# A graph layer with experts on one core: VectorE takes over the low part of the third expert weight, ScalarE the gating of output rows

## The chip, the cores and the metric

The kernel runs on one core of a Trainium2 chip. The metric is the device time of one execution in microseconds (us). The program is compiled once; the same inputs are used in every run.

## The reference, cut to what matters

A graph layer and a linear attention are followed by a feed-forward layer of 8 experts, and only that last layer is touched here. Each of 6250 nodes (256 columns) picks its two best experts; their outputs are weighted by gates and added.

```python
probs = softmax(flat @ router_w.T)
topk_probs, topk_idx = top_k(probs, 2)
gates = scatter(topk_probs / (sum(topk_probs) + 1e-9), topk_idx)
h = silu(flat @ w1[e].T) * (flat @ w3[e].T)
y = h @ w2[e].T
out = sum over e of gates[:, e] * y[:, e]
```

## The kernel before, in words

Five stages run one after the other: projection and mixing, the edges, routing (it writes each chosen row, with its gate, into a region of its expert in HBM), the experts, and a last stage that adds the two outputs of each node. The function `experts` is the fourth stage, from about 1660 to 2480 us of the span.

It works in blocks of 256 rows (`BLK`), all of one expert. There are 54 blocks in this run, two to a turn of the loop (`b` is 0 or 1). Each block loads its 256 rows (`xr`, 258 KB) and the three weights of its expert anew (684 KB each): index 0 is w1, index 1 is w3, index 2 is w2, the **third weight**, laid out as 114 partitions of 1536 numbers. TensorE runs all products in fp32r with both factors split into a high part (`w_high`, a rounded copy that ScalarE writes, L1744) and a low part (`w_low`, whole minus high): three products replace one (L1787 to L1789).

Of each weight there is a single whole buffer, `w_whole[j]`, and two buffers each of high and low. So SyncE may only load `w_whole[j]` for the next block when the low part of the present one has been computed. SyncE issues in a fixed order per block: `xr`, w1, w3, w2, each after its own wait:

```python
for j, wT in enumerate((w1T, w3T, w2T)):
    sp.wait_ge(w_low_ok[j], s)
    hold(sp)
    sp.dma_start(w_whole[j][:, :, :], ...).then_inc(w_in[j], 16)
```

The hidden units go in three groups, g = 0, 1, 2. For each group TensorE computes both hidden products (`hidden`, into the banks `ffn_h1a` and `ffn_h3a`, or b); ScalarE applies Silu (`ffn_s`, L1766); VectorE multiplies (`ffn_h`, L1684); ScalarE rounds the result (`ffn_h_high`, L1769); VectorE subtracts (`ffn_h_low`, L1689); and TensorE runs the output products (`outputs`, into `ffn_ya` and `ffn_yb`). TensorE's order in a block is: hidden of g=0, outputs of g=2 of the block before, hidden of g=1, outputs of g=0, the transposes of the next block's rows, hidden of g=2, outputs of g=1. `outputs` of g=0 waits for the block's low third weight too:

```python
pe.wait_ge(h_low_ok[g], 2 * i + b + 1)
if g == 0:
    pe.wait_ge(w_low_ok[2], 2 * i + b + 1)
```

Each engine's order is written out by hand. ScalarE, after each group, rounds one weight of the **next** block: w1 after g=0, w3 after g=1, w2 after g=2 (`high_weights(*after, g)`). So the third weight's high part is the last thing it does in a block, and the Silu of the next block's g=0 stands behind it. VectorE subtracts the low parts of w1 and w3 of the next block at the end of its g=0 and g=1 (`low_weights`, L1648), and in g=0, between `ffn_h` and `ffn_h_low`, it multiplies the finished rows of the block before by their gates (`gated_rows`, L1668: two TENSOR_SCALAR from the banks `ffn_ya`, `ffn_yb` into `ffn_y`). GpSimd computes the low part of the third weight (`low_output_weights`, L1578), then waits for the gated rows and issues two indirect stores of 128 rows each (L1592) to `expert_outputs`.

Of the kernel before, what the change touches and what calls it, by code (L numbers as in the profile page):

```python
# [1493 lines left out]
def experts(nc, sent_d, counts, w1T, w3T, w2T, ident, zeros, y_d):  # L1494
# [7 lines left out]
    with ExitStack() as ctx:  # L1502
# [66 lines left out]
        def _(pool):  # L1569
# [5 lines left out]
            def low_output_weights(i, b):  # L1575

                pool.wait_ge(w_high_ok[2], 2 * i + b + 1)
                pool.tensor_tensor(w_low[2][:, b, :, :], w_whole[2][:, :, :], w_high[2][:, b, :, :].bitcast(F32),  # L1578
                                   ALU.subtract).then_inc(w_low_ok[2], 1)

            low_output_weights(0, 0)
            filled, last_turn = filled_turns(pool)

            @turns_until(pool, filled, TURNS)
            def _(i):
                for b in range(2):
                    low_output_weights(*following(i, b))
                    pool.wait_ge(y_ok[b], TB * i + TB)
                    hold(pool)
                    for tt in range(TB):  # L1590

                        pool.indirect_dma_start(y_d, bass.IndirectOffsetOnAxis(tags[:, b, tt, 0:1].bitcast(I32), 0),  # L1592
                                                y[:, b, tt, :], None, bounds_check=2 * NODES - 1, oob_is_err=False).then_inc(stored[b], 16)
# [5 lines left out]
        def _(dve):  # L1599
# [63 lines left out]
            def gated_rows(i, b):  # L1663
                dve.wait_ge(stored[b], 16 * TB * i)
                dve.wait_ge(used[2], 2 * i + b + 1)
                dve.wait_ge(tags_ok[b], i + 1)
                for tt in range(TB):
                    dve.tensor_scalar(y[:, b, tt, :], py[tt][:, 0:DIM], tags[:, b, tt, 1:2], None, ALU.mult).then_inc(y_ok[b], 1)  # L1668

# [6 lines left out]
            def _(i):  # L1676
                for b in range(2):
                    s, before, after = 2 * i + b, preceding(i, b), following(i, b)
                    for g in range(3):
# [6 lines left out]
                        if g == 0 and exists(*before):  # L1686
                            gated_rows(*before)
                        dve.wait_ge(h_high_ok[g], s + 1)
                        dve.tensor_tensor(h_low[:, g, :, :], h[:, :, :], h_high[:, g, :, :].bitcast(F32), ALU.subtract).then_inc(h_low_ok[g], 1)  # L1689

                        if g == 1:
                            low_rows(*after)
# [4 lines left out]
            gated_rows(last_turn, 1)  # L1697
# [36 lines left out]
        def _(act):  # L1734
# [17 lines left out]

            high_rows(0, 0)
# [6 lines left out]
            def _(i):  # L1760
                for b in range(2):
                    s, after = 2 * i + b, following(i, b)
                    for g in range(3):
# [5 lines left out]
                        act.activation(h_high[:, g, :, :], h[:, :, :], ACT.Copy).then_inc(h_high_ok[g], 1)  # L1769
                        if g == 1:  # L1770
                            high_rows(*after)
                        high_weights(*after, g)

# [156 lines left out]
```

## Time and profile before

| what | us |
|---|---|
| three runs, median | 2551.39 |
| lowest and highest | 2550.1 and 2552.38 |
| the profiled execution's own time | 2551.4 |
| its span, first to last instruction | 2549.8 |
| granted TensorE clock, mean over the span | 0.850 of 2.4 GHz |

The profile is of one execution. Times in rows are in us from the span's start; a row of the timeline is start, duration, engine, line, operation, output<-input, shapes, and in brackets the idle time of the engine just before and what ended it. SPq is SyncE's queue of loads. Durations of neighbours on one engine overlap a little, since each ends only when its last write is through. The chain that ended last reaches back only some 58 us, into the last stage, so it says nothing of the experts.

### The profile page before, as it was taken

How to read it: one execution, taken by the hardware profiler on the slowest of the kernel's cores; microseconds unless marked ns; L12 is line 12 of the kernel's file. 1: busy time of each engine (PE TensorE's matmuls, PEld its weight loads, DVE VectorE, ACT ScalarE, POOL GpSimd, SP SyncE). 2: the span in 40 equal slices, each digit the busy share in tenths (PEclk: the TensorE clock that was granted, in tenths of full speed). 3: DMA queues.
4: the chain of work that ended last, by engine and by line, in shares of the span. 5: the costliest groups of instructions: out<-in, count | busy, mean ns of one | idle time of the engine just before them, and what ended most of it. 6: DMA issues, size and time to landing. Idle time of an engine off the chain costs nothing. (4 is left out here: it accounts for less than half of the span.)

```text
span 2549.8 us, 47003 instructions
## 1 busy us (share of the span) xinstructions
PE 2019.2 (79%) x12040; PEld 1701.2 (67%) x12040; DVE 1740.2 (68%) x4374; ACT 1027.6 (40%) x2164; POOL 1297.5 (51%) x1295
## 2 busy tenths in 40 slices
PE   5999588989899999998978810079999999999960
PEld 4888366666666666666657700078899899899960
DVE  4888577777777777787758841146666666666654
ACT  3555233333333333333324422045555555555540
POOL 1333367777777777777732237424434434434430
PEclk8999778887887888888877755589999999999985
DMA  6222367666666666666644412255565565565558
GB/s 192 87 91 87 116 179 197 194 195 191 193 196 194 189 193 194 193 197 195 194 125 143 143 48 104 84 173 180 167 183 180 170 183 177 172 187 175 174 164 301
DMA packets 245484, 427.01 MB, mean 167 GB/s; under 512 B 47460, under 2 KB 157910, under 8 KB 245328
## 3 DMA queue, kind: packets, MB, share of 16 engines
q1 hardware_dynamic: 184996, 264.18, 34.1%
q0 software_dynamic: 54016, 156.13, 21.6%
q10 hardware_dynamic: 6444, 6.40, 0.7%
q8 instruction: 9, 0.15, 0.0%
q14 instruction: 19, 0.16, 0.0%
HBM read 355.22 MB, written 73.02 MB: 168 GB/s over the span
## 5 line engine op out<-in xcount | busy, mean ns | idle before, releaser
L612 POOL DMA_INDIRECT edge_G<-node_table,edge_idx x784 | 749.6, 956 | 245.2 <-issue 229.9
L887 PE MATMUL edge_O<-edge_G,edge_oh 128*128 128x264 f32 x1568 | 477.7, 468 | 0.0
L1578 POOL TENSOR_TENSOR ffn_w_low<-ffn_w_whole,ffn_w_high 114x1536 fp32r<-114x1536 f32 x55 | 192.2, 3495 | 491.5 <-ACT ffn_w_high L1744 491.5
L887 PEld LDWEIGHTS edge_O<-edge_G,edge_oh 128*128 128x128 f32 x1568 | 357.3, 235 | 76.8 <-issue 0.5
L851 PE MATMUL edge_R<-edge_erw,edge_oht 128*128 128x32 f32 x1582 | 225.3, 299 | 85.5 <-ACT edge_oht L785 85.3
L851 PEld LDWEIGHTS edge_R<-edge_erw,edge_oht 128*128 128x128 f32 x1582 | 217.3, 219 | 107.8 <-issue 73.4
L812 ACT ACTIVATE edge_W<-edge_q 128x56 f32<-128x56 f32 x112 | 24.8, 221 | 610.1 <-DVE edge_q L717 610.1
L1744 ACT ACTIVATE ffn_w_high<-ffn_w_whole 128x1368 fp32r<-128x1368 f32 x165 | 228.8, 1387 | 95.0 <-DMA ffn_w_whole<-in_w2T 92.1
L1689 DVE TENSOR_TENSOR ffn_h_low<-ffn_h,ffn_h_high 114x512 fp32r<-114x512 f32 x162 | 187.9, 1160 | 76.1 <-ACT ffn_h_high L1769 76.1
L732 DVE TENSOR_TENSOR edge_G<-edge_G,edge_W 128x1792 f32<-128x1792 f32 x112 | 225.5, 2013 | 0.2 <-ACT edge_W L812 0.2
L1769 ACT ACTIVATE ffn_h_high<-ffn_h 114x512 fp32r<-114x512 f32 x162 | 102.4, 632 | 226.9 <-DVE ffn_h L1684 226.9
L1648 DVE TENSOR_TENSOR ffn_w_low<-ffn_w_whole,ffn_w_high 128x1368 fp32r<-128x1368 f32 x110 | 173.5, 1577 | 27.1 <-ACT ffn_w_high L1744 27.1
L1782 PE MATMUL ffn_Ta<-ident,ffn_xr 128*128 128x128 f32 x112 | 17.7, 282 | 176.4 <-DMA ffn_xr<-rows_by_expert 176.4
L1787 PE MATMUL ffn_ya<-ffn_w_high,ffn_h_high 114*128 114x256 f32 x324 | 95.3, 294 | 66.5 <-DVE ffn_h_low L1689 66.5
L1592 POOL DMA_INDIRECT expert_outputs<-ffn_y,ffn_tags x108 | 130.5, 1208 | 25.2 <-issue 23.3
L1782 PEld LDWEIGHTS ffn_Ta<-ident,ffn_xr 128*128 128x128 f32 x112 | 13.4, 144 | 177.6 <-DMA ffn_xr<-rows_by_expert 177.6
L1401 POOL DMA_INDIRECT rows_by_expert<-route_rows,route_slot_now x100 | 98.1, 981 | 54.6 <-issue 53.1
L755 DVE TENSOR_TENSOR edge_oh<-edge_W,edge_rel 128x896 f32<-128x896 f32 x112 | 120.1, 1072 | 0.0
L785 ACT ACTIVATE edge_oht<-edge_gap,edge_one 112x896 f32<-112x896 f32 x113 | 117.8, 1042 | 3.7
L782 ACT ACTIVATE edge_gap<-edge_dstb,edge_wneg 112x896 f32<-112x896 int32 x113 | 115.9, 1026 | 0.0
L1684 DVE TENSOR_TENSOR ffn_h<-ffn_s,ffn_h3a 114x512 f32<-114x512 f32 x81 | 55.1, 681 | 88.5 <-ACT ffn_s L1766 88.5
L1787 PEld LDWEIGHTS ffn_ya<-ffn_w_high,ffn_h_high 114*128 114x128 f32 x324 | 61.2, 189 | 76.1 <-issue 74.1
(299 smaller groups left out, 5795.8 us busy)
## 6 DMA issues: line engine op xcount, KB each, us to landing
edge_dstb<-in_dst_cols SPq DMA_DIRECT2D x114, 448.0 KB
ffn_w_whole<-in_w1T SPq DMA_DIRECT2D x56, 684.0 KB, 8.7
ffn_w_whole<-in_w3T SPq DMA_DIRECT2D x56, 684.0 KB, 6.7
ffn_w_whole<-in_w2T SPq DMA_DIRECT2D x56, 684.0 KB
aggregate<-edge_osum SPq DMA_DIRECT2D x112, 132.0 KB
ffn_xr<-rows_by_expert SPq DMA_DIRECT2D x56, 258.0 KB, 7.2
edge_G<-node_table,edge_idx POOLq DMA_INDIRECT x784
fin_y<-expert_outputs SPq DMA_DIRECT2D x12, 1024.0 KB, 9.7
```

What stands on the lines that cost most here:

```text
L612: pool.indirect_dma_start(G[:, b, t, :], None, table, bass.IndirectOffsetOnAxis(idx[:, half, b, t:t + 1], 0)).then_inc(gathered[b], 16)
L732: dve.tensor_tensor(g4, g4, weight_p.rearrange("p (t h o) -> p t h o", t=ET, o=1) .to_broadcast([P, ET, H, GDIM]), ALU.mult).then_inc(msg_ ...
L755: dve.tensor_tensor(oh[:, c, :, :], iota_p.rearrange("p (o n) -> p o n", o=1).to_broadcast([P, ET, P]), rel[:, ds(g, 1), :].rearrange("p o ...
L785: act.activation(oht[0:WINDOW, c, :], gap[:, c, :], ACT.Relu, bias=one[0:WINDOW, 0:1], scale=-1.0).then_inc(oht_ok[c], 1)
L851: last = pe.matmul(pR[c][:, t * HT:(t + 1) * HT], oht[:, c, t * P:(t + 1) * P], erw[:, c, :], start=True, stop=True)
L887: pe.matmul(pO[c][:, 0:AGG], oh[:, c, t, :], G[:, b, t, 0:AGG], start=(t == 0), stop=False)
L1578: pool.tensor_tensor(w_low[2][:, b, :, :], w_whole[2][:, :, :], w_high[2][:, b, :, :].bitcast(F32), ALU.subtract).then_inc(w_low_ok[2], 1)
L1592: pool.indirect_dma_start(y_d, bass.IndirectOffsetOnAxis(tags[:, b, tt, 0:1].bitcast(I32), 0), y[:, b, tt, :], None, bounds_check=2 * NODE ...
L1648: dve.tensor_tensor(w_low[j][:, b, :, :], w_whole[j][:, :, :], w_high[j][:, b, :, :].bitcast(F32), ALU.subtract).then_inc(w_low_ok[j], 1)
L1689: dve.tensor_tensor(h_low[:, g, :, :], h[:, :, :], h_high[:, g, :, :].bitcast(F32), ALU.subtract).then_inc(h_low_ok[g], 1)
L1744: act.activation(w_high[j][:, b, :, :], w_whole[j][:, :, :], ACT.Copy).then_inc(w_high_ok[j], 1)
L1787: pe.matmul(out, left[0], right[0], start=start, stop=False)
```

## The change

On GpSimd `low_output_weights` goes; only the stores are left. VectorE computes that low part by its own `low_weights(i, b, 2)`, placed in g=0 of the block itself, behind `ffn_h_low` and ahead of the low part of the next block's w1. `gated_rows` goes from VectorE to ScalarE, where it stands in g=0 behind `ffn_h_high` and ahead of the rounding of the next block's w1; it becomes an ACTIVATE Copy with the gate as scale.

```diff
--- before.py
+++ after.py
@@ -1572,19 +1572,11 @@
             pool.iota(blk_i[:, :], [[1, ENTRIES]], base=0, channel_multiplier=0).then_inc(counted, 1)
             pool.iota(filler[:, :, DIM:DIM + 1].bitcast(I32), [[0, TB], [0, 1]], base=2 * NP, channel_multiplier=0).then_inc(counted, 1)
 
-            def low_output_weights(i, b):
-
-                pool.wait_ge(w_high_ok[2], 2 * i + b + 1)
-                pool.tensor_tensor(w_low[2][:, b, :, :], w_whole[2][:, :, :], w_high[2][:, b, :, :].bitcast(F32),
-                                   ALU.subtract).then_inc(w_low_ok[2], 1)
-
-            low_output_weights(0, 0)
             filled, last_turn = filled_turns(pool)
 
             @turns_until(pool, filled, TURNS)
             def _(i):
                 for b in range(2):
-                    low_output_weights(*following(i, b))
                     pool.wait_ge(y_ok[b], TB * i + TB)
                     hold(pool)
                     for tt in range(TB):
@@ -1660,13 +1652,6 @@
                 dve.wait_ge(stored[b], 16 * TB * i)
                 dve.tensor_copy(tags[:, b, :, :].bitcast(I32), xr[:, b, :, DIM:SENT].bitcast(I32)).then_inc(tags_ok[b], 1)
 
-            def gated_rows(i, b):
-                dve.wait_ge(stored[b], 16 * TB * i)
-                dve.wait_ge(used[2], 2 * i + b + 1)
-                dve.wait_ge(tags_ok[b], i + 1)
-                for tt in range(TB):
-                    dve.tensor_scalar(y[:, b, tt, :], py[tt][:, 0:DIM], tags[:, b, tt, 1:2], None, ALU.mult).then_inc(y_ok[b], 1)
-
             low_rows(0, 0)
             keep_tags(0, 0)
             for j in range(2):
@@ -1675,7 +1660,7 @@
             @turns_until(dve, filled, TURNS)
             def _(i):
                 for b in range(2):
-                    s, before, after = 2 * i + b, preceding(i, b), following(i, b)
+                    s, after = 2 * i + b, following(i, b)
                     for g in range(3):
                         q, nq = banks_of(i, b, g)
                         dve.wait_ge(s_ok[q], nq + 1)
@@ -1683,18 +1668,18 @@
                         dve.wait_ge(h_low_ok[(g - 1) % 3], s + (g > 0))
                         dve.tensor_tensor(h[:, :, :].rearrange("p c n -> p (c n)"), s1[:, q, :, :].rearrange("p c n -> p (c n)"),
                                           ph3[q][0:HW, :], ALU.mult).then_inc(h_ok[g], 1)
-                        if g == 0 and exists(*before):
-                            gated_rows(*before)
                         dve.wait_ge(h_high_ok[g], s + 1)
                         dve.tensor_tensor(h_low[:, g, :, :], h[:, :, :], h_high[:, g, :, :].bitcast(F32), ALU.subtract).then_inc(h_low_ok[g], 1)
 
+                        if g == 0:
+                            low_weights(i, b, 2)
                         if g == 1:
                             low_rows(*after)
                         if g == 2:
                             keep_tags(*after)
                         else:
                             low_weights(*after, g)
-            gated_rows(last_turn, 1)
+            low_weights(filled, 0, 2)
 
         @block.sync
         def _(sp):
@@ -1750,6 +1735,13 @@
                     act.wait_ge(h_up[q], nq - 2)
                 act.activation(x_high[:, b, :, :].rearrange("p k n -> p (k n)"), pT[b][:, :], ACT.Copy).then_inc(x_high_ok[b], 1)
 
+            def gated_rows(i, b):
+                act.wait_ge(stored[b], 16 * TB * i)
+                act.wait_ge(used[2], 2 * i + b + 1)
+                act.wait_ge(tags_ok[b], i + 1)
+                for tt in range(TB):
+                    act.activation(y[:, b, tt, :], py[tt][:, 0:DIM], ACT.Copy, scale=tags[:, b, tt, 1:2]).then_inc(y_ok[b], 1)
+
             high_rows(0, 0)
             for j in range(3):
                 high_weights(0, 0, j)
@@ -1767,9 +1759,12 @@
                         act.wait_ge(h_ok[g], s + 1)
                         act.wait_ge(used[g], s)
                         act.activation(h_high[:, g, :, :], h[:, :, :], ACT.Copy).then_inc(h_high_ok[g], 1)
+                        if g == 0 and exists(*preceding(i, b)):
+                            gated_rows(*preceding(i, b))
                         if g == 1:
                             high_rows(*after)
                         high_weights(*after, g)
+            gated_rows(last_turn, 1)
 
         @block.tensor
         def _(pe):
```

VectorE's instructions in one block (the second of the first turn; `ffn_w_low` of 114x1536 is the third weight's, 128x1368 those of w1 and w3). Before:

```order
L1684 TENSOR_TENSOR ffn_h<-ffn_s,ffn_h3b 114x512
L1668 TENSOR_SCALAR ffn_y<-ffn_ya,ffn_tags 128x256
L1668 TENSOR_SCALAR ffn_y<-ffn_yb,ffn_tags 128x256
L1689 TENSOR_TENSOR ffn_h_low<-ffn_h,ffn_h_high 114x512
L1648 TENSOR_TENSOR ffn_w_low<-ffn_w_whole,ffn_w_high 128x1368
L1684 TENSOR_TENSOR ffn_h<-ffn_s,ffn_h3a 114x512
```

And the same place with the change:

```order
L1669 TENSOR_TENSOR ffn_h<-ffn_s,ffn_h3b 114x512
L1672 TENSOR_TENSOR ffn_h_low<-ffn_h,ffn_h_high 114x512
L1640 TENSOR_TENSOR ffn_w_low<-ffn_w_whole,ffn_w_high 114x1536
L1640 TENSOR_TENSOR ffn_w_low<-ffn_w_whole,ffn_w_high 128x1368
L1669 TENSOR_TENSOR ffn_h<-ffn_s,ffn_h3a 114x512
```

The two gating instructions are gone from between `ffn_h` and `ffn_h_low`, and one subtraction of 114x1536 has come in behind `ffn_h_low`. ScalarE's instructions at the seam of two blocks, with the change (the row of 114x1536 rounds the third weight of the block that begins behind it):

```order
L1729 ACTIVATE ffn_w_high<-ffn_w_whole 114x1536
L1758 ACTIVATE ffn_s<-ffn_h1b 114x512
L1761 ACTIVATE ffn_h_high<-ffn_h 114x512
L1743 ACTIVATE ffn_y<-ffn_ya,ffn_tags 128x256
L1743 ACTIVATE ffn_y<-ffn_yb,ffn_tags 128x256
L1729 ACTIVATE ffn_w_high<-ffn_w_whole 128x1368
```

Before, the same rows stood there without the two of `ffn_y`. No table load has come in. On GpSimd the subtraction L1578 is gone from the loop and from ahead of it; its loop holds only the wait for the gated rows and the two stores per block (now L1584).

## Rows read from the trace of the kernel before

**Rows 1.** Busy us by engine (PE, PEld, DVE, ACT, POOL), clock, DMA share, GB/s, steady stretch.
```profile
1700.00:2450.00 750.00, 689.82 (x5728) 680.77 (x5727) 505.36 (x614) 408.11 (x513) 302.17 (x153) 0.99 0.60 178
```

**Rows 2.** Waits in the steady stretch: total us, times, longest.
```profile
...
ACT ffn_w_high L1744 <- DMA ffn_w_whole<-in_w2T: 83.0, 51, 2.3
...
PE ffn_ya L1787 <- DVE ffn_h_low L1689: 60.2, 48, 1.9
...
```

**Rows 3.** Waits of SyncE's load queue in that stretch.
```profile
SPq L110 <- POOL ffn_w_low L1578: 383.0, 51, 8.1
```

**Rows 4.** Timeline, all engines, one round of the third weight.
```profile
...
1903.71 0.33 SPq L1724 DMA_DIRECT2D ffn_w_whole<-in_w2T  x1
...
1903.71 1.26 POOL L1592 DMA_INDIRECT expert_outputs<-ffn_y,ffn_tags  x1 [0.16 <-issue]
...
1906.23 0.63 ACT L1769 ACTIVATE ffn_h_high<-ffn_h 114x512 fp32r<-114x512 f32 x1 [2.61 <-DVE ffn_h L1684]
...
1906.45 0.37 SPq L1724 DMA_DIRECT2D ffn_w_whole<-in_w1T  x1
...
1906.89 0.69 DVE L1689 TENSOR_TENSOR ffn_h_low<-ffn_h,ffn_h_high 114x512 fp32r<-114x512 f32 x1 [0.70 <-ACT ffn_h_high L1769]
...
1907.50 0.68 DVE L1654 TENSOR_TENSOR ffn_x_low<-ffn_Ta,ffn_x_high 128x512 fp32r<-128x512 f32 x1
...
1910.37 0.37 SPq L1724 DMA_DIRECT2D ffn_w_whole<-in_w3T  x1
...
1912.93 1.49 ACT L1744 ACTIVATE ffn_w_high<-ffn_w_whole 114x1536 fp32r<-114x1536 f32 x1 [1.46 <-DMA ffn_w_whole<-in_w2T]
...
1914.32 0.58 ACT L1766 ACTIVATE ffn_s<-ffn_h1a 114x512 f32<-114x512 f32 x1
...
1914.50 3.50 POOL L1578 TENSOR_TENSOR ffn_w_low<-ffn_w_whole,ffn_w_high 114x1536 fp32r<-114x1536 f32 x1 [8.06 <-ACT ffn_w_high L1744]
...
1915.03 0.69 DVE L1684 TENSOR_TENSOR ffn_h<-ffn_s,ffn_h3a 114x512 f32<-114x512 f32 x1 [2.75 <-ACT ffn_s L1766]
...
1915.74 0.63 ACT L1769 ACTIVATE ffn_h_high<-ffn_h 114x512 fp32r<-114x512 f32 x1 [0.85 <-DVE ffn_h L1684]
...
1916.42 2.14 DVE L1689 TENSOR_TENSOR ffn_h_low<-ffn_h,ffn_h_high 114x512 fp32r<-114x512 f32 x1
...
1918.16 0.33 SPq L1724 DMA_DIRECT2D ffn_w_whole<-in_w2T  x1
...
1928.90 0.58 ACT L1766 ACTIVATE ffn_s<-ffn_h1b 114x512 f32<-114x512 f32 x1
...
1929.52 0.69 DVE L1684 TENSOR_TENSOR ffn_h<-ffn_s,ffn_h3b 114x512 f32<-114x512 f32 x1 [2.80 <-ACT ffn_s L1766]
...
```

**Rows 5.** Groups by line and form in the steady stretch: busy us, mean ns.
```profile
...
L1648 DVE TENSOR_TENSOR ffn_w_low<-ffn_w_whole,ffn_w_high 128x1368 fp32r<-128x1368 f32 x102 | 160.8, 1577 | 22.1 <-ACT ffn_w_high L1744 22.1
...
L1744 ACT ACTIVATE ffn_w_high<-ffn_w_whole 128x1368 fp32r<-128x1368 f32 x103 | 137.6, 1336 | 0.0
...
L1751 ACT ACTIVATE ffn_x_high<-ffn_Ta 128x512 fp32r<-128x512 f32 x26 | 15.1, 582 | 0.0
...
```

**Rows 6.** Timeline, the first block and the start of the second.
```profile
...
1677.66 1.49 ACT L1744 ACTIVATE ffn_w_high<-ffn_w_whole 114x1536 fp32r<-114x1536 f32 x1 [6.04 <-DMA ffn_w_whole<-in_w2T]
...
1680.46 0.60 ACT L1766 ACTIVATE ffn_s<-ffn_h1a 114x512 f32<-114x512 f32 x1
...
1682.81 0.34 SPq L1724 DMA_DIRECT2D ffn_w_whole<-in_w2T  x1
...
1690.55 0.37 SPq L1724 DMA_DIRECT2D ffn_w_whole<-in_w3T  x1
...
1691.88 1.49 ACT L1744 ACTIVATE ffn_w_high<-ffn_w_whole 114x1536 fp32r<-114x1536 f32 x1
...
```

**Rows 7.** Timeline, the last rounding and the last load of the third weight.
```profile
...
2469.80 1.48 ACT L1744 ACTIVATE ffn_w_high<-ffn_w_whole 114x1536 fp32r<-114x1536 f32 x1 [1.71 <-DMA ffn_w_whole<-in_w2T]
...
2474.94 0.33 SPq L1724 DMA_DIRECT2D ffn_w_whole<-in_w2T  x1
...
```

## The prediction

> **What bounds the kernel now.** I read the steady stretch of the experts first, by engine [rows 1]. From 1700 to 2450 us TensorE is busy 689.82 of 750 us, VectorE 505, ScalarE 408. TensorE looks like the bound, and its idle time is 60.2 us. The view of the waits names all of it [rows 2]: 60.2 us of `outputs` waiting for VectorE's `ffn_h_low`. The same view holds a second line that matters more: 51 times, once in every block, ScalarE stands for w2's load before it can round it, 83.0 us in all. SyncE's own queue shows the other half [rows 3]: it holds that load back, 383.0 us in 51 blocks, until GpSimd has subtracted the third weight.
>
> These are links of one closed loop, which the timeline shows [rows 4]. There is one whole buffer of w2. SyncE issues its load at 1903.71; ScalarE can round it at 1912.93, after 9.22 us; GpSimd subtracts from 1914.50, 1.57 later, for 3.50; SyncE issues the next load at 1918.16, 0.16 behind the end. 9.22 + 1.57 + 3.50 + 0.16 = 14.45 us, with no slack in any link. From the rounding of the second block at 1691.88 [rows 6] to that of the 55th weight at 2469.80 [rows 7] lie 53 rounds, 777.92 us, **14.68 us each**. Without the load they are 1.57 + 3.50 + 0.16 = 5.23, so the load takes 9.45 on the mean.
>
> TensorE hangs on that loop: ScalarE's Silu of g=0 stands behind the rounding (1.39 us after its start [rows 4]), then come `ffn_h`, `ffn_h_high` and `ffn_h_low`, for which TensorE waits. Its own work is 689.82 / 750 x 14.68 = 13.50 us per round. Taking work off the other engines helps only if the loop itself gets shorter.
>
> **The change, part by part.** Count from the start of w2's rounding.
>
> 1. *Before*: `w_low[2]` is done at 1.57 + 3.50 = 5.07, the next load issued at 5.23.
>
> 2. *The subtraction moves behind `ffn_h_low`.* The time before it is read in one round [rows 4]: Silu starts 1.39 after the rounding, `ffn_h` 0.71 later (0.62 in the round after, so 0.66 on the mean), `ffn_h_high` 0.71 later. The collision in `ffn_h_low` disappears: beside GpSimd's subtraction it took 2.14 us, at 1906.89 without it 0.69. There it started 0.66 behind the start of `ffn_h_high`, and VectorE's next instruction 0.61 behind its own. So the new subtraction starts at 1.39 + 0.66 + 0.71 + 0.66 + 0.61 = 4.03.
>
> 3. *Its price on VectorE.* The trace has the same operation at 1368 columns, 1.577 us [rows 5], and at 512, 0.69 [rows 4]: (1.577 - 0.69) / 856 = 1.04 ns per column, so 168 more make 1.75 us. Done at 5.78, load issued 0.16 later at **5.94**: 0.71 us more per round than 5.23. VectorE is twice as fast at the subtraction as GpSimd, but GpSimd began it at 1.57, in parallel with four steps which it now stands behind.
>
> 4. *The load's own time* is the unknown. SyncE keeps its order: w1 goes out 2.74 behind w2 [rows 4], as before. But GpSimd's stores, the first of which was issued with w2 until now (1903.71 both), go out as soon as rows are gated, 1.2 to 1.8 us ahead of w2 (point 7), and collide less with it. In the other direction w3, issued 6.66 behind w2 so far, comes up to 0.71 nearer, since w2 goes out later and w3 does not. The nearest row is the second block, ahead of which nothing had been stored and w3 was issued 7.74 behind w2: 1682.81 to 1691.88, at most 9.07 us [rows 6], 0.38 under the mean. If all of that is the stores', taking one of the two aside gives 0.19; if one store makes it all, 0.38; if it is all w3's, 1.08 nearer by now, then another 0.71 costs 0.25. I take 0.19 less, for the stores move by more than w3 does; ends -0.38 and +0.25. The round becomes 9.26 + 5.94 = **15.20**, 0.52 longer; 53 rounds make **+27.6 us**.
>
>    In a sentence that the sum does without: by the Trainium skill (DMA: Bandwidth & Descriptors, "Queues, rings and completion order") each DMA engine takes turns between the queues it has work for, packet by packet, so a store delays w2's load only while both have packets on an engine. By that rule moving one store wholly aside could give up to the 0.38 that the second block gives back, a round of 15.01 and 10 us less than my sum. The trace cannot separate a store from w3 here.
>
> 5. *The first block.* Its rounding is at 1677.66, its Silu at 1680.46 (a table load lies between), the load issued at 1682.81, 5.15 later [rows 6]. Now 2.80 + 0.66 + 0.71 + 0.66 + 0.61 + 1.75 + 0.16 = 7.35: **+2.2 us**. The load behind it keeps its 9.07 as it had no stores beside it.
>
> 6. *The end.* The last rounding starts at 2469.80, the last load at 2474.94, 5.14 later [rows 7]. No Silu stands there, so VectorE can subtract at once: 1.57 + 1.75 + 0.16 = 3.48, **-1.7 us**; the last stores, no longer behind 3.5 us of GpSimd, come earlier too.
>
> 7. *Gating on ScalarE* costs nothing by itself. Bounds for one ACTIVATE of 256 columns from a bank: 0.58 us, the row of 512 columns [rows 5], and half of it. `ffn_h_high` starts at 2.76 and takes 0.63 [rows 4], so the rows are gated by 3.97 to 4.55, and GpSimd, which waits for nothing else, issues 0.16 later. TensorE's next `outputs`, which overwrites the banks, waits for the subtraction until 5.78 anyway. What is queued behind the gating is the rounding of w1 (1.34 us [rows 5]), done by 5.89; VectorE comes to it at about 5.7, has the low part of w1 1.58 later, by 7.5, and SyncE asks for it at 5.94 + 2.74 = 8.68. That is the cover, 1.2 us; beyond it every further delay would move w1's load. Taking the two multiplications off VectorE gains nothing: they lay in the 1.4 us in which VectorE waited for `ffn_h_high`.
>
> Sum: 27.6 + 2.2 - 1.7 = **+28.1 us**. The profiled execution took 2551.4, as the median of the three runs (2551.39): **2579.5 us**. The forecast's own range: a load 0.38 shorter gives 15.01, +17.5 + 0.5 = 2569; 0.19 longer gives 15.64, +50.9 + 0.5 = 2603. Behind it, TensorE has 13.50 of work in 15.2, so it waits 1.7 a round where it waited 1.2.
>
> **Rivals.**
>
> *Faster: TensorE is freed.* If the load were not what ends last, the 1.45 us that `ffn_h_low` loses beside GpSimd would come off TensorE's wait. At most 60.2 / 51 = 1.18 a block over 54 blocks, -64 us: 2487. For it: the wait names `ffn_h_low` [rows 2], and the stretch [rows 4] shows it at three times its price. Against it: w2 is awaited in every block, and the load would have to take 13.50 - 5.94 = 7.56 us, 1.9 less than the mean, for the new loop to fit. The Trainium skill speaks for this rival (GPSIMD Engine Reference, "Specifications"): GpSimd's way to SBUF is shared with VectorE, to the harm of VectorE's instructions that have two inputs there. The trace agrees, 2.14 against 0.69 us; it does not say that this time is on the loop. Chance 0.10.
>
> *No change: the load gives back what the loop takes.* It decides at a load of 8.74 us, 0.71 under the mean: then the round stays 14.68 and the sum is +0.5, 2552. That is double what the second block, without any store, shows. Chance 0.13.
>
> *Slower by more: TensorE's clock falls in the longer waits.* Granted clock in the stretch is 0.99 with 1.2 us of waiting a round [rows 1]. TensorE becomes the bound when 13.50 / clock passes 15.2, at 0.89; at a clock of 0.80 the round would be 16.9, +117 us: 2669. Chance 0.04.
>
> **How the numbers follow.** Forecast 0.73, the rivals 0.10, 0.13, 0.04. A measurement of this kernel can tell some 0.2%, 5 us, from no change. Faster 0.10; within 0.13; slower 0.77. The range goes from the no-change case to the forecast's upper end: 2553 to 2603; it leaves out the faster rival, the clock, and half of the no-change case.
>
> **What would show it.** Right: rounds of about 15.2 us between the roundings of w2; w2's load issued about 5.9 us after the rounding starts; ScalarE still waiting for w2's load in every block; `ffn_h_low` at 0.69 everywhere and the new subtraction at 1.75; TensorE's wait now ended by `w_low` and longer than 60.2 us. Wrong: ScalarE no longer waiting for w2, rounds under 14.7, or a load under 8.8 us.

## The result, and the profile after

The changed kernel takes 2625.07 us in the median of four runs (2621.3 to 2630.51), the kernel before 2551.69 (2550.1 to 2552.38): ratio 1.029, 95% interval 1.0269 to 1.0311. The forecast was 2579.5 with a range of 2553 to 2603. The direction is right, the size is not: +28 us were forecast, +73 came. The profiled execution took 2621.3, its span 2619.7.

First the timeline of one round of the third weight, as [rows 4] showed it before (start, duration, engine, line, operation, output<-input; in brackets the idle time ahead and what ended it):

```profile
...
1899.56 1.49 ACT L1729 ACTIVATE ffn_w_high<-ffn_w_whole 114x1536 fp32r<-114x1536 f32 x1 [1.80 <-DMA ffn_w_whole<-in_w2T]
...
1900.95 0.58 ACT L1758 ACTIVATE ffn_s<-ffn_h1a 114x512 f32<-114x512 f32 x1
...
1901.65 0.69 DVE L1669 TENSOR_TENSOR ffn_h<-ffn_s,ffn_h3a 114x512 f32<-114x512 f32 x1 [3.10 <-ACT ffn_s L1758]
...
1902.37 0.63 ACT L1761 ACTIVATE ffn_h_high<-ffn_h 114x512 fp32r<-114x512 f32 x1 [0.85 <-DVE ffn_h L1669]
...
1902.91 0.46 ACT L1743 ACTIVATE ffn_y<-ffn_ya,ffn_tags 128x256 f32<-128x256 f32 x1
...
1903.04 0.69 DVE L1672 TENSOR_TENSOR ffn_h_low<-ffn_h,ffn_h_high 114x512 fp32r<-114x512 f32 x1 [0.70 <-ACT ffn_h_high L1761]
...
1903.27 0.47 ACT L1743 ACTIVATE ffn_y<-ffn_yb,ffn_tags 128x256 f32<-128x256 f32 x1
...
1903.65 1.75 DVE L1640 TENSOR_TENSOR ffn_w_low<-ffn_w_whole,ffn_w_high 114x1536 fp32r<-114x1536 f32 x1
...
1904.59 1.67 POOL L1584 DMA_INDIRECT expert_outputs<-ffn_y,ffn_tags  x1 [13.13 <-ACT ffn_y L1743]
...
1905.56 0.33 SPq L1709 DMA_DIRECT2D ffn_w_whole<-in_w2T  x1
...
1911.66 0.37 SPq L1709 DMA_DIRECT2D ffn_w_whole<-in_w3T  x1
...
1915.46 1.49 ACT L1729 ACTIVATE ffn_w_high<-ffn_w_whole 114x1536 fp32r<-114x1536 f32 x1 [2.70 <-DMA ffn_w_whole<-in_w2T]
...
```

The chain of the prediction is there step by step. From the rounding at 1899.56 it goes through Silu, `ffn_h`, `ffn_h_high`, `ffn_h_low` to the new subtraction of 1.75 us at 1903.65, which is 4.09 after the rounding (forecast 4.03). The load goes out at 1905.56, 6.00 after it (forecast 5.94). The two gating instructions stand on ScalarE with 0.46 and 0.47 us. Then comes what was not forecast: the load issued at 1905.56 is rounded at 1915.46, after 9.90 us. Note also GpSimd's store: its rows are gated by 1903.74, but it is issued at 1904.59, so it goes out 0.97 ahead of w2's load, and takes 1.67 us to issue, until 0.70 behind that load's issue. w3 follows w2 by 6.10 here.

The first block, the start of the second and the last round (the same columns), as [rows 6, 7] before:

```profile
...
1672.08 1.49 ACT L1729 ACTIVATE ffn_w_high<-ffn_w_whole 114x1536 fp32r<-114x1536 f32 x1 [4.75 <-DMA ffn_w_whole<-in_w2T]
...
1679.41 0.34 SPq L1709 DMA_DIRECT2D ffn_w_whole<-in_w2T  x1
...
1687.15 0.60 ACT L1758 ACTIVATE ffn_s<-ffn_h1a 114x512 f32<-114x512 f32 x1 [2.13 <-PE ffn_h3a L1784]
...
1689.04 1.47 ACT L1729 ACTIVATE ffn_w_high<-ffn_w_whole 114x1536 fp32r<-114x1536 f32 x1
...
2541.67 1.49 ACT L1729 ACTIVATE ffn_w_high<-ffn_w_whole 114x1536 fp32r<-114x1536 f32 x1 [1.10 <-DMA ffn_w_whole<-in_w2T]
...
2545.11 0.33 SPq L1709 DMA_DIRECT2D ffn_w_whole<-in_w2T  x1
...
```

From 1689.04 to 2541.67 are 53 rounds, 852.63 us: **16.09 us each**, where 14.68 were needed before and 15.20 forecast. The first load is issued 7.33 after the rounding (forecast 7.35), the last 3.44 (forecast 3.48).

The steady stretch by engine, columns as in [rows 1]:

```profile
...
1700.00:2450.00 750.00, 665.88 (x5221) 657.32 (x5220) 441.86 (x512) 405.15 (x560) 128.66 (x92) 0.94 0.57 163
...
```

Its waits (total us, times, longest), as in [rows 2]:

```profile
...
ACT ffn_w_high L1729 <- DMA ffn_w_whole<-in_w2T: 92.9, 39, 3.5
...
PE ffn_ya L1782 <- DVE ffn_w_low L1640: 84.1, 46, 3.4
...
ACT ffn_s L1758 <- PE ffn_h3a L1784: 29.6, 30, 2.2
...
```

TensorE now waits 84.1 us for `ffn_w_low` where it waited 60.2 for `ffn_h_low`. ScalarE stands 92.9 us for w2's load, 39 times; the stretch has 750 / 16.09 = 46.6 rounds, so in some seven of them it does not. The third row stood there before as well:

```profile
...
ACT ffn_s L1766 <- PE ffn_h3a L1789: 22.1, 35, 2.1
...
```

It is somewhat longer now, and TensorE's granted clock is lower, 0.94 in the mean of the stretch where it was 0.99 (of 2.4 GHz). TensorE's work is 665.88 / 750 x 16.09 = 14.28 us a round, still under the round. VectorE's two subtractions, by line and form (busy us, mean ns), show that the collision with GpSimd is gone:

```profile
...
L1672 DVE TENSOR_TENSOR ffn_h_low<-ffn_h,ffn_h_high 114x512 fp32r<-114x512 f32 x140 | 97.0, 693 | 97.8 <-ACT ffn_h_high L1761 97.8
...
L1640 DVE TENSOR_TENSOR ffn_w_low<-ffn_w_whole,ffn_w_high 114x1536 fp32r<-114x1536 f32 x46 | 80.5, 1751 | 0.0
...
```

`ffn_h_low` is at 0.69 us in all 162 groups, where [rows 4] had one at 2.14.

**Where the 70 us are.** In all that follows two numbers are read from the timeline of a kernel: the *round*, from one rounding of w2 (ScalarE, 114x1536) to the next, and the *load*, from the issue of w2's DMA in SyncE's queue to that rounding, each as a mean over the 53 rounds. What the round has beside the load is the *chain*.

| us | before | forecast | after |
|---|---|---|---|
| chain, rounding to issue | 5.23 | 5.94 | 6.10 |
| load, issue to rounding | 9.45 | 9.26 | 9.99 |
| round | 14.68 | 15.20 | 16.09 |

The chain of 6.10 is the mean of 45 rounds at 5.95 and eight that are 0.8 to 1.0 us longer. Before, none of the 53 was late. One of the eight, from the timeline:

```profile
...
1866.46 1.47 ACT L1729 ACTIVATE ffn_w_high<-ffn_w_whole 114x1536 fp32r<-114x1536 f32 x1
...
1868.81 0.60 ACT L1758 ACTIVATE ffn_s<-ffn_h1a 114x512 f32<-114x512 f32 x1 [0.88 <-PE ffn_h3a L1784]
...
1873.44 0.33 SPq L1709 DMA_DIRECT2D ffn_w_whole<-in_w2T  x1
...
```

Here Silu starts 2.35 after the rounding instead of 1.39, for it waits for TensorE's `ffn_h3a`, and the load goes out 6.98 after the rounding. So the round grew by 1.41: 0.72 in the rounds that were on time (0.71 forecast), 0.15 by the late ones, and 0.54 by the load, which was to become 0.19 shorter. 53 x 1.41 = 74.7, the first block +2.7 (14.22 before, 16.96 now), the end -1.7: 75.7. The first rounding came 5.6 us earlier in this execution (1672.08, before 1677.66 [rows 6]), ahead of anything that the change touches; 2.4 of it are a first load of w2 of 11.82 us instead of 14.23. 75.7 - 5.6 = 70.1, and the profiled executions differ by 2621.3 - 2551.4 = 69.9.

The trace also has every DMA packet, and w2's load is the 684 packets of 1024 bytes in SyncE's queue. The last of them is through 8.46 us behind the issue before and 9.05 now (means of the 53 rounds); the rounding starts 0.99 and 0.94 later. In the second block, whose load has no store beside it, the last packet is through after 8.23 us before and 8.12 now. So in the one block without stores the load did not grow. Its rounding comes right behind ScalarE's own work, 9.07 us behind the issue before and 9.63 now; now it is ScalarE that is late, by the wait of 2.13 us for TensorE shown above (1.00 before).

### The profile page after: what moved, and what is told of

Its sections match the earlier page's. It is cut to its first block and busy times, and to the rows that moved or that the text cites. A ratio compares the mean times of both kernels' runs of the same rounds, so it can differ in the third digit from the quotient of the medians.

```text
span 2619.7 us, 47004 instructions
## 1 busy us (share of the span) xinstructions
PE 2046.2 (78%) x12040; PEld 1728.5 (66%) x12040; DVE 1719.6 (66%) x4321; ACT 1067.8 (41%) x2272; POOL 1126.6 (43%) x1240
## 5 line engine op out<-in xcount | busy, mean ns | idle before, releaser
L1584 POOL DMA_INDIRECT expert_outputs<-ffn_y,ffn_tags x108 | 150.3, 1392 | 762.2 <-ACT ffn_y L1743 732.5
L1640 DVE TENSOR_TENSOR ffn_w_low<-ffn_w_whole,ffn_w_high 128x1368 fp32r<-128x1368 f32 x165 | 265.6, 1637 | 29.7 <-ACT ffn_w_high L1729 29.7
L1672 DVE TENSOR_TENSOR ffn_h_low<-ffn_h,ffn_h_high 114x512 fp32r<-114x512 f32 x162 | 112.2, 693 | 113.1 <-ACT ffn_h_high L1761 113.1
L1669 DVE TENSOR_TENSOR ffn_h<-ffn_s,ffn_h3b 114x512 f32<-114x512 f32 x81 | 55.3, 683 | 84.9 <-ACT ffn_s L1758 84.9
```

Of the source, the lines that this page charges most:

```text
L1640: dve.tensor_tensor(w_low[j][:, b, :, :], w_whole[j][:, :, :], w_high[j][:, b, :, :].bitcast(F32), ALU.subtract).then_inc(w_low_ok[j], 1)
```

## The experiments

Four explanations of the load's 0.54 were to be told apart. *Stores*: the two stores of a block, issued 0.9 ahead of w2's load and 1.0 behind it (before: together with it and 1.57 behind), lengthen it. *w3*: the load of w3 is issued nearer behind w2's, 6.1 us in 30 of the 53 rounds instead of 6.66 on the mean, and takes from it. *Gating* on ScalarE holds up something. *Clock*: the rounds are longer because TensorE's clock falls. Kernels of one call (one batch of runs) ran on one chip with their own runs of the kernel before; the second and third call ran on the same chip, the first on another. Edits are shown against the changed kernel, cut at `...`. A table of what was read, with the issue of the two stores and of w3 counted from that of w2's load, means of the rounds:

| kernel | median us | ratio (95%) | load | round | stores | w3 |
|---|---|---|---|---|---|---|
| *first call*, before | 2520.01 | | | | | |
| e1_low_only | 2608.44 | 1.0351 (1.0334 to 1.0368) | 9.71 | 15.72 | -1.52, +1.00 | 6.45 |
| e2_gate_only | 2519.97 | 1.0005 (0.999 to 1.002) | 8.88 | 14.12 | +0.02, +1.58 | 6.67 |
| e3_low_first | 2507.07 | 0.9946 (0.9929 to 0.9964) | off the loop | 13.88 | +2.74, +4.03 | 9.44 |
| e4_store_wait | 2535.05 | 1.0052 (1.0031 to 1.0072) | 8.38 | 14.38 | +0.78, +2.50 | 6.12 |
| *second call*, before | 2551.19 | | | | | |
| after_again | 2626.05 | 1.0291 (1.0272 to 1.0309) | 10.0 | 16.14 | -0.91, +1.01 | 6.56 |
| e7_first_early | 2615.34 | 1.0245 (1.0228 to 1.0262) | 9.83 | 15.91 | -0.96, +2.79 | 6.50 |
| e5_w3_late | 2593.18 | 1.0161 (1.0144 to 1.0178) | 9.51 | 15.48 | -0.91, +1.01 | 8.69 |
| e6_warm | 2625.39 | 1.0283 (1.0264 to 1.0301) | 10.12 | 16.07 | -0.91, +1.00 | 6.10 |
| *third call*, before | 2554.24 | | | | | |
| e4_again | 2571.64 | 1.0064 (1.0045 to 1.0083) | 8.97 | 15.05 | +0.78, +2.50 | 6.21 |
| e9_both_late | 2569.63 | 1.0059 (1.0039 to 1.0079) | 9.02 | 15.09 | +0.78, +2.50 | 8.35 |
| e8_few_rows | 2626.43 (one run) | not compared | 9.41 | 15.43 | -0.91, +0.87 | 6.34 |
| e3_again | 2506.97 | 0.9813 (0.9788 to 0.9837) | off the loop | 13.88 | +2.74, +4.03 | 9.45 |

The chip of the first call runs the kernel before 31 to 34 us faster than that of the second and third. e2_gate_only, which has the loop of before, shows where: its load takes 8.88 us there and not 9.45. So loads are compared on one chip, or with the same kernel on both chips. The change itself has a load of 9.99 in the result's execution and 10.0 in the second call, so these two may be compared too.

### Which half of the change costs

**e1_low_only** has the new subtraction, and leaves the gating on VectorE:

```diff
...
 dve.tensor_tensor(h[...], s1[...], ph3[q][0:HW, :], ALU.mult).then_inc(h_ok[g], 1)
+if g == 0 and exists(*preceding(i, b)):
+    gated_rows(*preceding(i, b))
 dve.wait_ge(h_high_ok[g], s + 1)
...
 act.activation(h_high[:, g, :, :], h[:, :, :], ACT.Copy).then_inc(h_high_ok[g], 1)
-if g == 0 and exists(*preceding(i, b)):
-    gated_rows(*preceding(i, b))
...
```

> The subtraction of the third weight on VectorE in the block as in the change, the gating of rows left on VectorE as before. Theory A (the load of the third weight takes longer because other transfers come nearer to it; the loop is what counts): the time between two roundings of the third weight stays 15.9 to 16.2 us, the load 9.9 to 10.1, the time 2615 to 2630 us: all of the loss is in this half. Theory B (TensorE's longer waits lower its clock, and a slower TensorE holds up the Silu): the same time, granted clock 0.93 to 0.95 in the stretch 1700 to 2450. Theory C (the gating costs ScalarE what the loop loses): at most 2595 us.

**e2_gate_only** has the gating on ScalarE, and leaves the subtraction on GpSimd:

```diff
+low_output_weights(*following(i, b))
 pool.wait_ge(y_ok[b], TB * i + TB)
...
-if g == 0:
-    low_weights(i, b, 2)
```

> The gating of rows on ScalarE as in the change, the subtraction of the third weight left on GpSimd as before. Theories A and B: the loop (load, rounding, GpSimd's subtraction) has no link that changed, and the stores still stand behind the subtraction: rounds of 14.7 us, 2551 plus or minus 6 us. Theory C: above 2570 us.

e2 is at 1.0005 and e1 at 1.0351: the whole loss is in the moved subtraction, and the gating on ScalarE costs nothing that can be measured, as forecast.

### Is it the place on VectorE, and is it the stores

**e3_low_first** is the change with the subtraction at the start of g=0, ahead of the wait for Silu, so that it follows the rounding at once:

```diff
 q, nq = banks_of(i, b, g)
+if g == 0:
+    low_weights(i, b, 2)
 dve.wait_ge(s_ok[q], nq + 1)
...
 dve.tensor_tensor(h_low[:, g, :, :], ...)
-if g == 0:
-    low_weights(i, b, 2)
```

> The changed kernel with VectorE's subtraction of the third weight moved to the start of the block, ahead of the product that waits for Silu. From the rounding's start to the next load: 1.57 + 1.75 + 0.16 = 3.5 us in place of 6.0, beside Silu and not behind it. Theory A: with a load of 9.5 to 10 us the loop is 13.0 to 13.5, no longer than TensorE's own 13.5 a round: rounds of 13.6 to 14.0 us, 2490 to 2515 us. Theory B: TensorE hardly waits, the clock returns to 0.99; the same time. If the new subtraction delays the first product of a group enough that TensorE waits for that, 2530 to 2560 us.

One round from its timeline:

```profile
...
1900.25 1.47 ACT L1729 ACTIVATE ffn_w_high<-ffn_w_whole 114x1536 fp32r<-114x1536 f32 x1
...
1901.62 0.57 ACT L1758 ACTIVATE ffn_s<-ffn_h1a 114x512 f32<-114x512 f32 x1
...
1901.75 1.76 DVE L1640 TENSOR_TENSOR ffn_w_low<-ffn_w_whole,ffn_w_high 114x1536 fp32r<-114x1536 f32 x1 [0.61 <-ACT ffn_w_high L1729]
...
1903.43 0.68 DVE L1671 TENSOR_TENSOR ffn_h<-ffn_s,ffn_h3a 114x512 f32<-114x512 f32 x1
...
1903.67 0.33 SPq L1709 DMA_DIRECT2D ffn_w_whole<-in_w2T  x1
...
1914.13 1.47 ACT L1729 ACTIVATE ffn_w_high<-ffn_w_whole 114x1536 fp32r<-114x1536 f32 x1
...
```

VectorE begins 1.50 behind the start of the rounding and the load goes out 3.42 behind it, 2.5 less than in the change. The load then is no longer what ends last: the rounding at 1914.13 has no wait in brackets. The round is 13.88, and the kernel takes 2507.07 us, less than the kernel before on this chip (2520.01) and far less than e1_low_only. The stores follow the load here, too, but since the loop no longer hangs on the load, that does not decide the time.

**e4_store_wait** keeps the change and holds GpSimd's stores until the subtraction is done, that is until w2's load goes out:

```diff
 for b in range(2):
+    pool.wait_ge(w_low_ok[2], 2 * i + b + 2)
     pool.wait_ge(y_ok[b], TB * i + TB)
```

> The changed kernel, but GpSimd issues its two stores only when the low part of the third weight is done, so that they stand to the load as in the kernel before (0 and 1.6 us behind its issue). Theory A, the stores' half: the load falls from 10.0 back to 9.45 to 9.7, rounds of 15.5 to 15.8 us, 2590 to 2610 us. Theory B: load and rounds unchanged, 2620 to 2630 us.

With this one wait the ratio is 1.0052, where the change had 1.029 on another chip. It delays the stores and changes nothing else, and the load is 8.38 us, under the 8.88 that e2 had on the same chip. Since the change itself had not run on that chip, it was run again beside the change's (e4_again, below).

### How much is the second store, how much w3, how much the clock

**after_again** is the changed kernel once more, as the reference of this call.

> The changed kernel itself, on the chip of the three runs beside it, as their reference. All theories: 1.027 to 1.037 of the kernel before; load of the third weight 0.5 to 1.1 us longer than in the kernel before on the same chip; TensorE's clock 0.93 to 0.95 between 1700 and 2400 us.

It repeats the result: 1.0291, load 10.0, round 16.14.

**e7_first_early** leaves the first store where the change has it and holds the second until `ffn_h` of g=1:

```diff
 for tt in range(TB):
+    if tt == 1:
+        pool.wait_ge(h_ok[1], 2 * i + b + 2)
+        hold(pool)
     pool.indirect_dma_start(y_d, ...)
...
 low_weights(filled, 0, 2)
+dve.sem_inc(h_ok[1], 1)
```

> The changed kernel with only the second of GpSimd's two stores of a block held back, until VectorE has multiplied the second group: the first still goes out 0.9 us ahead of the third weight's load, the second about 2.3 us behind it (1.0 in the change). Theory A1 (the store ahead of the load makes the load long): the load stays within 0.2 us of the changed kernel's, the time within 0.4% of it. Theory A2 (the store 1.0 us behind the load does): the load falls by 0.8 us or more and the time to within 1% of the kernel before.

The second store moves from +1.01 to +2.79 and the load shortens by 0.17. The second store is a small part.

**e5_w3_late** holds the load of w3 until the last `ffn_h_low` of the block:

```diff
 sp.wait_ge(w_low_ok[j], s)
 hold(sp)
+if j == 1 and not is_first(i):
+    sp.wait_ge(h_low_ok[2], s - 1)
+    hold(sp)
```

> The changed kernel with the load of w3 held back until the third group's low part is done, 1 to 2 us later than in the change (6.5 us behind the third weight's load, now 8). Theory W (w3 coming nearer stretches the third weight's load, as the prediction's upper end had it): the load falls by 0.3 us or more, 15 to 30 us off the time. Theory A (the stores do it): the load within 0.15 us of the changed kernel's; the time the same within 0.4%, or somewhat more if w3 is then late for its own rounding.

w3 now follows 8.69 us behind w2 on the mean (8.08 to 9.39), and the load falls from 10.0 to 9.51. One late round of ten is left (chain 5.97 for 6.14). So w3 2.1 us farther off returns half a microsecond here. Of that, w2's last packet is through only 0.17 sooner (8.88 for 9.05); 0.33 is the time from there to the rounding (0.62 for 0.95). But 1.0161 is far from 1.0052, and w3 had stood at 6.66 before with a load of 9.45, nearly where the change has it on the mean, 6.52.

**e6_warm** gives TensorE 14 more matmuls per block, whose results nothing reads, in the place where it waits:

```diff
 pe.wait_ge(y_ok[1 - b], TB * (i + b))
+for _n in range(14):
+    pe.matmul(py[0][:, DIM:2 * DIM], x_high[:, b, 0, 0:P], x_high[:, b, 1, :], start=True, stop=True)
 outputs(i, b, 0)
```

> The changed kernel with 14 extra products in TensorE's wait ahead of the output products of the first group; they write columns of a bank that nobody reads, so TensorE does more work and the result is the same. Theory B (TensorE's clock falls in its longer waits, and a slower TensorE then holds up the Silu and so the loop): the granted clock goes back to 0.98 or more, the few rounds whose rounding-to-load time is a microsecond too long disappear, and the time falls by 5 to 15 us against the changed kernel. Theory A: the load stays as long as in the changed kernel, so no more than that comes back.

Its steady stretch by engine:

```profile
...
1700.00:2450.00 750.00, 708.81 (x5889) 698.72 (x5888) 443.86 (x514) 402.70 (x559) 131.57 (x94) 1.00 0.58 162
...
```

The granted clock is back at 1.00, with TensorE busy for 708.81 us instead of 665.88, and no round is late (chain 5.95). The time is the same, 1.0283. Of the 0.19 that the chain gained the load gave 0.11 away: w3 now comes 6.10 behind w2 in every round, where a late round had put it up to 7.4 behind, and the load is 10.12. In after_again, too, the load is 10.17 in the 29 rounds with w3 at 6.1 and 9.81 in the other 24. So with the clock back the late rounds are gone and the loss stays. The clock alone does not make the late rounds: e5 has one of them at a clock of 0.95 in the same stretch.

### The stores against w3

**e4_again** and **e9_both_late** ran where the kernel before takes 2554.24: the first is e4_store_wait unchanged, the second has both edits, of e4 and of e5.

> The kernel of e4_store_wait once more, beside the next three on one chip. Theory A (it is when the stores run, against the third weight's load): at most 1.008 of the kernel before, load at least 0.3 us shorter than in the kernel before on this chip. Theory W alone (w3's nearness, which here is 6.1 us): the load as long as in the change, 1.025 or more; the earlier run would then have been a matter of its chip.

> Both delays in the changed kernel: the stores behind the third weight's load (as e4) and w3 issued some 8 us behind it (as e5). If the two act apart: another 0.3 to 0.5 us less load than e4_again, 15 to 25 us less time. If w3 only matters where the stores had stretched the load beyond w3's issue: load and time as in e4_again, within 0.15 us and 0.4%.

e4_again has a load of 8.97 with w3 at 6.21. With the stores in place of the change it was 10.0 on the same chip (after_again): their place is worth 1.0 us of load, the largest effect of a single edit on the load where the loop hangs on it. e9 moves w3 from 6.21 to 8.35 and the load does not change, 9.02. So w3's nearness costs something only with the stores in the place of the change: it is not a second cause beside them. One round of e4_again, where the store now follows the load:

```profile
...
1911.97 0.33 SPq L1710 DMA_DIRECT2D ffn_w_whole<-in_w2T  x1
...
1912.81 1.36 POOL L1585 DMA_INDIRECT expert_outputs<-ffn_y,ffn_tags  x1 [12.17 <-DVE ffn_w_low L1641]
...
1920.74 1.49 ACT L1730 ACTIVATE ffn_w_high<-ffn_w_whole 114x1536 fp32r<-114x1536 f32 x1 [1.56 <-DMA ffn_w_whole<-in_w2T]
...
```

**e8_few_rows** leaves the stores in the place of the change but lets each store only 16 of its 128 rows; the rest of the table is filled with zeros ahead of the experts, so the output lacks most of the experts' rows and the whole time, which includes that fill (39.8 us until it has landed), stands for nothing. The load is what is read:

```diff
-pool.indirect_dma_start(y_d, bass.IndirectOffsetOnAxis(tags[:, b, tt, 0:1].bitcast(I32), 0),
-                        y[:, b, tt, :], None, ...)
+pool.indirect_dma_start(y_d, bass.IndirectOffsetOnAxis(tags[0:16, b, tt, 0:1].bitcast(I32), 0),
+                        y[0:16, b, tt, :], None, ...)
```

> The changed kernel with 16 of 128 rows in each of GpSimd's stores, so seven in eight rows of the experts' output stay out of the result; the table they go to is filled with zeros ahead of the stage, which adds some 40 to 60 us there, so only the load and the rounds count. Theory A: with hardly any store traffic the load falls by 0.5 us or more against the changed kernel, to at most that of the kernel before. If the load stays within 0.2 us of the changed kernel's, it is not the stores' traffic.

With 16 rows the load is 9.41: 0.6 of the 1.0 goes with seven eighths of the rows, so most of it is the stores' own traffic. 9.41 is still 0.44 above e4_again's 8.97, with an eighth of the rows. The view of the DMA queues shows the place (packets, MB, share of 16 engines; q1 carries SyncE's loads, q0 GpSimd's stores). It is one round of the change, from 0.8 to 2.4 us behind the issue of w2's load:

```profile
...
q1 hardware_dynamic: 45, 0.05, 30.7%
...
q0 software_dynamic: 30, 0.08, 14.8%
...
```

The same stretch of a round of e4_again:

```profile
...
q1 hardware_dynamic: 105, 0.11, 28.6%
...
```

And of e8_few_rows:

```profile
...
q1 hardware_dynamic: 78, 0.08, 35.0%
...
q0 software_dynamic: 20, 0.01, 2.6%
...
```

In the change the stores move 0.08 MB there and the load 0.05; with the stores behind, the load has 0.11 MB through and no store has a packet yet; with few rows 0.08. Single rounds differ: over the 53 rounds the load's mean in this stretch is 0.060 MB in the change, 0.094 in e4_again, 0.091 in e8 and 0.093 before. The kernel before has 0.08 MB of its stores there as well, so it is not the amount alone but when it comes. The load's first packet leaves 0.94 to 0.95 us behind its issue in all these kernels (means). The first store's first packet leaves 1.84 us behind the load's issue in the kernel before, **1.28 in the change** and 2.78 in e4_again, in every round within 0.03. One round of the change, 1.0 to 1.8 us behind the load's issue:

```profile
...
q1 hardware_dynamic: 23, 0.02, 32.4%
q0 software_dynamic: 30, 0.04, 14.0%
...
```

The same stretch of a round of the kernel before, where no store has a packet yet:

```profile
...
q1 hardware_dynamic: 30, 0.03, 21.2%
...
```

So a store that is issued ahead of the load did not run ahead of it: GpSimd's instruction lasts until 0.70 us behind the load's issue. In e1_low_only the store is issued some 0.6 us earlier and only its instruction is longer, 2.21 us for 1.61 on the mean; it ends at 0.70 again, and the first packet leaves at 1.28 again:

```profile
...
1899.66 2.27 POOL L1584 DMA_INDIRECT expert_outputs<-ffn_y,ffn_tags  x1 [12.16 <-DVE ffn_y L1660]
...
1901.24 0.33 SPq L1719 DMA_DIRECT2D ffn_w_whole<-in_w2T  x1
...
```

Both times the instruction begins during VectorE's subtraction, whose end also releases the load, and ends 0.86 us behind that end; whether the subtraction holds it up was not tested. By the packets the change is 0.31 us behind the kernel before when a tenth of w2 is through (2.54 and 2.23 us), 0.24 at four tenths, 0.56 at six tenths and 0.59 at the end. So about half is lost at the start, where the first store's packets now are, and the other half from 4 to 5.3 us, where packets of the stores, of the next rows and of w1 come together and the runs do not tell them apart. e8 keeps up with e4_again until six tenths are through (4.78 and 4.70 us) and loses its rest by eight tenths (6.32 and 5.90). There w1's packets have begun, in e8 0.4 us sooner (4.97 and 5.39) though w1 is issued at the same distance (2.98 and 2.96).

**e3_again** is the version that beats both, on this chip:

> The kernel of e3_low_first once more, on the chip of these runs: 0.978 to 0.996 of the kernel before, rounds of 13.7 to 14.0 us whatever the load takes, since TensorE is the bound there and ScalarE no longer waits for the third weight's load.

2506.97 us, ratio 0.9813, and 2507.07 in the first call: the kernel before differs by 34 us between these two, this one does not, for w2's load is off its loop. Its steady stretch:

```profile
...
1700.00:2450.00 750.00, 722.91 (x5869) 699.11 (x5867) 498.79 (x579) 443.50 (x632) 131.76 (x107) 0.99 0.59 185
...
```

TensorE is busy for 722.91 of 750 us, 13.38 of a round of 13.88. That is nearly the bound that the prediction's faster rival spoke of, reached by another place of the same subtraction.

## Why the prediction missed

*Point 4, the load's own time, is the step that failed.* It said that the stores, issued ahead of w2's load, "collide less with it", and took 9.26 us, 0.19 less than before, with ends at -0.38 and +0.25. Measured is 9.99: +0.54, outside both ends. The sign of the store's effect was wrong, because the step took the time of issue for the time of the traffic. Issued 0.9 ahead of the load, the first store sends its first packet 1.28 us behind the load's issue, 0.3 behind the load's own first one; before, it came at 1.84. So the change did not move the store out ahead of the load but into its start. Issued 0.8 behind, it comes at 2.78, and the load is 8.97 instead of 10.0 (e4_again, after_again). The second store has 0.17 of that (e7); by difference the first store has most, but it was not moved alone. The other part of the step, w3 up to 0.71 nearer for at most 0.25, was not tested at its own size: w3 came 0.14 nearer on the mean, and e5's half microsecond is for a move of 2.1. In proportion 0.14 would be some 0.03 (an estimate from e5), so w3 is a small part of the 0.54.

The reading of the second block misled. Its 9.07 us are an upper end, for ScalarE came to that rounding only then; by the packets the load without stores is 0.23 shorter than the mean (8.23 and 8.46), not 0.38. And it showed that stores cost something, but not that the cost depends on when their packets meet the load; the ends were built from distances of issue alone. Between the profiled executions 69.9 - 28.1 = 41.8 us were missed: 0.73 us x 53 = 39 are the load, 0.15 x 53 = 8 the late rounds, 0.5 the first block, and the earlier start takes 5.6 back.

The rule weighed there (the Trainium skill, DMA: Bandwidth & Descriptors, "Queues, rings and completion order"), that an engine takes turns between the queues it has work for, would have returned up to 0.38 had a store been moved wholly aside. The store was not moved aside: at 0.8 to 2.4 us behind the load's issue q0 has 0.08 MB there, as before. With both stores later, the load is 0.48 shorter than before (8.97 against 9.45), somewhat more than those 0.38. That taking turns between the two queues is all of it the runs don't bear out: e8, with an eighth of the rows, is still 0.44 above e4_again.

*Point 7* had a smaller miss inside: the stores were to go out 0.16 behind the gated rows, 1.2 to 1.8 ahead of the load. GpSimd, now idle for 13 us ahead of the first, needed 0.85, so that one stood only 0.9 ahead and the second 1.0 behind. e1_low_only, with the gating on VectorE, has it 1.52 ahead, and a load of 9.71 on a chip where e2's is 8.88, +0.83; e4's there is 8.38. Its packets leave no earlier for it (1.28), so an issue 1.2 to 1.8 ahead, as forecast, would hardly have made point 4 right. That the gating itself costs nothing was right (e2).

*Points 1 to 3, 5 and 6* held: chain 5.95 in most rounds for 5.94, subtraction 1.75 for 1.75, `ffn_h_low` 0.69, first block 7.33 for 7.35, end 3.44 for 3.48. The forecast's +0.71 of chain is 37.6 us of the result and was right. Second block to first, +2.7 for +2.2: the chain has its 2.2, and ScalarE comes 0.56 later to the rounding there.

*The rivals.* The faster one (TensorE freed) fell: TensorE waits longer than before, for the other operand. Its condition, a loop shorter than TensorE's own work, was not met with the subtraction in this place; with e3's it was. The Trainium skill's rule named beside it (GPSIMD Engine Reference, "Specifications") on the shared way to SBUF agrees with 0.69 for 2.14 us, and the time was not on the loop. "The load gives back what the loop takes" needed 8.74 us and came near only in e4_again, 8.97. The clock did fall, to 0.94, short of the 0.89 at which it was to decide, and e6 shows that it decided nothing.

The sign "ScalarE still waiting for w2's load in every block" was not quite met: 39 times in 46.6 rounds.

**What stays open**: why the load keeps 0.44 us with an eighth of the stores' rows (e8 9.41 against e4_again 8.97), where w1's packets come sooner; whether the next rows and w1, which no run moved, cause the half of the loss that falls at 4 to 5.3 us; and why w3's distance matters only with the stores in the place of the change.

## What to carry to other kernels

A closed loop through a single buffer is priced by its chain, so work that is moved to a faster engine must be placed by when its input is ready: the same subtraction cost 73 us behind four steps and gained 13 to 47 us at the head of the block. When an edit frees an engine that issues DMAs, ask when their packets, and not their instructions, meet the transfer on which the loop hangs; holding a store that nobody waits for until that load is out cost one wait and returned 54 us (2626.05 to 2571.64). A clock that falls, and an engine that waits longer, can both be consequences: give the engine the work back and see whether the time moves.

## What the runs showed that was not expected

Two stores of GpSimd, the first issued 0.9 us ahead of a load of 0.70 MB, make that load 1.0 us longer than the same stores with the first issued 0.8 behind (10.0 and 8.97), although in neither order a store's packet leaves before the load's first. Moving the next load (w3) some 2 us off returns 0.5 us in the first order and nothing in the second (e5, e9).

GpSimd took longer from idle: 0.85 us from the gated rows to the store (1903.74 to 1904.59), where behind its own instruction it took 0.16 [rows 4]. In e4_again, idle too, its store comes 0.84 behind the issue of w2's load that the same subtraction released (1911.97 and 1912.81).

The same kernel differs between chips by 31 to 34 us (2520.01; 2551.19 and 2554.24), and the load is where: 8.88 and 9.45 us in the same loop. A kernel that does not hang on it, e3, has 2507 on both.

w2's load by itself leaves much of the DMA engines idle. In the kernel before, a stretch in which it has the queues nearly to itself reads, by the columns of [rows 1]:

```profile
...
1906.10:1907.50 1.40, 1.40 (x14) 1.40 (x13) 0.70 (x2) 1.27 (x3) 0.34 (x1) 1.00 0.41 143
...
```

The DMA share is 0.41, at 143 GB/s. The Trainium skill (DMA: Bandwidth & Descriptors, "Why a DMA increments its semaphore by 16 and not by 1") says that a load goes to the largest number of engines up to 16 that divides the slowest dimension of its source and of its target: an estimate for 114 rows is 6 of 16, 0.375, and the trace agrees nearly. No run here gave this load another shape.
